# Attention products 0 to 3 of the second softmax one step later, and GpSimd's residuals behind the last query update

## What was changed

TensorE issues `attend(0)` to `attend(3)` one step later, and `attend(4)` right behind `attend(3)` in step 15. VectorE's gated results and statistics of the first tiles follow by one step. GpSimd adds the residuals one step later as well, so the residual of tile 0 now stands behind the last query update (step 12), and that of tile 3 in step 15; that of tile 4 stays in step 15, behind `inv_std`.

```diff
 GpSimd
                     if b == 0 and s >= T:
                         wait(pool, nmax_ready, b, s + 1)
                         split_ffn(s - T)
+                    if s >= 10:
+                        attn_const(b, s - 10)
+                    if s >= 12:
+                        attn_residual(b, s - 12)
                     if s == UNITS - 1:
                         inv_std(b, 2)
-                    if s >= 10:
-                        attn_const(b, s - 10)
-                    if s >= 11:
-                        attn_residual(b, s - 11)
+                        attn_residual(b, TH)
 VectorE
                     if s == UNITS:
-                        attn_gated(b, s - T - 4)
                         tile_stats(b, TH - 1)
+                        attn_gated(b, TH)
                     if s >= 2 and not (s - 2 < T and by_dma(b, s - 2)):
                         prob_low(b, s - 2)
                     if s == UNITS - 1:
+                        attn_gated(b, TH - 1)
                         row_max(b, s)
...
                     if s == UNITS:
                         norm_apply(b, 2)
-                    if s >= T + 3 and s != UNITS - 1:
+                    if T + 4 <= s < UNITS - 1:
+                        attn_gated(b, s - T - 4)
+                    if s >= UNITS:
                         attn_gated(b, s - T - 3)
...
-                    if UNITS - TH <= s < UNITS - 1:
-                        tile_stats(b, s - UNITS + TH)
+                    if UNITS - TH < s < UNITS:
+                        tile_stats(b, s - UNITS + TH - 1)
 TensorE
-                    if s >= T + 3:
+                    if T + 4 <= s < UNITS:
+                        attend(b, s - T - 4)
+                    if s >= UNITS - 1:
                         attend(b, s - T - 3)
```

## The computation

```python
h = layernorm(x) * (1 + ca) + sa
Q, K, V = split(h @ c_attn_w + c_attn_b)
base_A = softmax(Q[:, :, :128] @ K[:, :, :128].T * SCALE)      # first softmax
cam = tanh((base_A @ V[:, :, :128]) * gate)                    # changes the queries
A = softmax(Q @ K.T * SCALE + cam @ K[:, :, :128].T * (SCALE * w))   # second softmax
x = x + ga * ((A @ V) @ c_proj_w + c_proj_b)                   # the attention products
h = layernorm(x) * (1 + cb) + sb
x = x + gb * (gelu(h @ proj1.T + b1) @ proj2.T + b2)           # the FFN
```

## Where the time went without the edit

| what | value |
|---|---|
| time, median of 3 runs | 299.72 us |
| the profiled execution: its time | 298.67 us |
| its span | 296.8 us |
| TensorE busy | 291.6 us (98%) |
| VectorE busy | 220.3 us (74%) |
| ScalarE busy | 161.6 us (54%) |
| GpSimd busy | 142.7 us (48%) |
| granted TensorE clock, mean | 0.999 |

### Its profile

One profiled execution on the slowest core, in us unless ns is written; L12 is line 12 of the kernel. 1 busy time (PEld: TensorE's weight loads), 2 busy tenths in 40 slices (PEclk: granted clock), 3 DMA queues, 4 the chain that ended last, 5 costly groups with the idle time before them and its releaser, 6 DMA issues.

```text
span 296.8 us, 4825 instructions
## 1 busy us (share of the span) xinstructions
PE 291.6 (98%) x1720; PEld 258.6 (87%) x1720; DVE 220.3 (74%) x431; ACT 161.6 (54%) x272; POOL 142.7 (48%) x185
## 2 busy tenths in 40 slices
PE   8999999999999999999999999999999999999995
PEld 7898988999988998888888888889998999888885
DVE  4796768787689989778975687697768995946632
ACT  2665766763443448616933686656443445924920
POOL 3435837497776548049033141564263145325523
PEclk9999999999999999999999999999999999999999
DMA  6991163358654000461231023346676200041002
GB/s 210 376 375 33 33 181 103 110 161 255 171 196 141 2 1 2 128 192 35 73 107 35 3 70 116 99 135 157 205 222 188 88 0 4 21 122 53 18 0 73
DMA packets 23864, 33.36 MB, mean 112 GB/s; under 512 B 2464, under 2 KB 19616, under 8 KB 23840
## 3 DMA queue, kind: packets, MB, share of 16 engines
q1 hardware_dynamic: 23840, 33.05, 36.7%
HBM read 18.89 MB, written 13.63 MB: 110 GB/s over the span
## 4 chain that ended last, share of the span: by engine, by line
PE 66%; DVE 14%; ACT 6%; DMA 5%; issue 4%; POOL 2%; SPq 2%; DVEq 0%; ACTq 0%; POOLq 0%
PE a_ps L1411 9%; PE s_ps L210 8%; PE s_ps L212 7%; PE s_ps L211 7%; PE a_ps L210 7%; PE a_ps L212 7%; PE a_ps L211 6%; DVE nmax L956 5%; DMA f32s<-turned 4%; PE a_ps L1410 4%; ACT prob L713 4%; DVE pt_lo L950 3%; DVE t_ps L934 2%; SPq L397 2%; PE s_ps L1188 2%
## 5 line engine op out<-in xcount | busy, mean ns | idle before, releaser
L713 ACT ACTIVATE prob<-s_ps,nmax 128x1024 f32<-128x1024 f32 x32 | 35.7, 1117 | 48.8 <-DVE nmax L956 46.9
L956 DVE TENSOR_REDUCE nmax<-s_ps 128x1 f32<-128x1024 f32 x32 | 38.9, 1215 | 5.9 <-PE s_ps L212 5.9
L698 ACT ACTIVATE pt_hi<-t_ps 128x512 fp32r<-128x512 f32 x60 | 33.8, 598 | 16.3 <-DVE t_ps L934 10.1
L1411 PE MATMUL a_ps<-w_two,pt_hi 128*128 128x512 f32 x120 | 41.7, 396 | 0.0
L950 DVE TENSOR_TENSOR pt_lo<-t_ps,pt_hi 128x512 fp32r<-128x512 f32 x60 | 38.5, 683 | 2.6 <-ACT pt_hi L698 2.0
L210 PE MATMUL s_ps<-k_hi,q_hi 128*128 128x512 f32 x96 | 37.8, 394 | 0.0
L212 PE MATMUL s_ps<-k_hi,q_lo 128*128 128x512 f32 x96 | 37.5, 391 | 0.0
L211 PE MATMUL s_ps<-k_lo,q_hi 128*128 128x512 f32 x96 | 37.5, 391 | 0.0
L210 PE MATMUL a_ps<-v_hi,pt_hi 128*128 128x256 f32 x128 | 36.4, 285 | 0.6 <-DVE pt_lo L950 0.5
L212 PE MATMUL a_ps<-v_hi,pt_lo 128*128 128x256 f32 x128 | 35.8, 280 | 0.0
L211 PE MATMUL a_ps<-v_lo,pt_hi 128*128 128x256 f32 x128 | 35.7, 279 | 0.0
(11 more groups left out here) (179 smaller groups left out, 750.6 us busy)
## 6 DMA issues: line engine op xcount, KB each, us to landing
turned<-prob SPq DMA_DIRECT2D x72, 128.0 KB, 2.4
f32s<-turned SPq DMA_DIRECT2D x16, 512.0 KB, 3.7
xn<-turned SPq DMA_DIRECT2D x6, 512.0 KB, 3.2
w_raw<-w_t SPq DMA_DIRECT2D x2, 1024.0 KB, 12.2
turned<-xn SPq DMA_DIRECT2D x16, 128.0 KB, 2.4
out<-x_all SPq DMA_DIRECT2D x16, 128.0 KB, 1.7
x_all<-x SPq DMA_DIRECT2D x3, 512.0 KB, 9.5
wmod_raw<-wmod SPq DMA_DIRECT2D x1, 1024.0 KB, 8.9
```

The costliest lines, as they stand in the source:

```text
L698: A(pt_hi[:, (u // 2) % 2, 4 * g:4 * g + 4, (u % 2) * P:(u % 2 + 1) * P], p_bank(b, u, g)[:, :].rearrange("p (t n) -> p t n", n=P), ACT.Co ...
L713: A(dst, src, ACT.Exp, bias=nmax[:, u:u + 1], accum_out=rsum[:, u:u + 1]).then_inc(exp_ready, 1)
L956: V.tensor_reduce(nmax[:, u:u + 1], s_ps[u % 2][:, :], AX.X, ALU.max, negate=True).then_inc(nmax_ready, 1)
L1411: last = M(o[:, :].rearrange("p (v n) -> p v n", v=2), gt_hi[:, c, n], w2_two[:, :, c, :], start=c == 0, stop=c == HC - 1)
```

## On the chip

Change in run time: +1.0%.

The changed kernel takes 302.38 us (median of 15 runs, 300.75 to 304.17) where the kernel before takes 299.58 us (median of 15, 298.62 to 300.62). The ratio is 1.0105, with a 95% interval of 1.0088 to 1.0122: it is slower by 2.8 us, or 1%. Medians are of all executions of a kernel; ratios compare those in the faster of the chip's two states alone, so a ratio is not exactly the quotient of two medians.

What follows compares the result with a forecast made beforehand. The prediction took TensorE, busy for 98% of the span, to bound the kernel. It summed 299.7 + 2.9 (batch 0) - 0.2 (batch 1), and a little off for less GpSimd-VectorE contention, to 302.3 us, between 300.9 and 303.5.

Steps and rivals of the forecast that it cites:

- The mechanism: Batch 0, step 15: tile 3's residual behind wait, split and constant; low halves of unit 14 start near 104.8, not 101.90.
- the last maximum would end near 99.7: Batch 0, VectorE: the last row maximum ends as before, near 99.7, as VectorE is nearly full there.
- all moves by 2.9 us: Batch 0, behind product 6: normalisation, gated product 5 and low halves of unit 15 keep their order, all 2.9 us later.
- Batch 1: No weight split there, residual in time, VectorE's order within 0.3 us of before; 0.2 us gained.
- the 0.67 us of product 2 in batch 0: Second softmax: TensorE's wait before product 2 is won by later products, but only lengthens the wait before product 6.
- strongest way to the other side: VectorE, no longer slowed by GpSimd, catches up behind the standstill; both early gaps vanish; ends near 299.0 us.

## Review

### Why the prediction was right in sum, and where its steps missed

The main cause of the loss is one residual: in batch 0 the change puts GpSimd's residual of tile 3 behind the wait for the last row maximum and behind the last FFN weight split. VectorE, which needs that residual for the norm's statistics before it makes the low halves of unit 14, stood still for 3.15 us, and TensorE, which needs the low halves, for 3.16 us ahead of product 6. With that residual and the constant in front of it moved ahead of the wait and the split, and all the rest of the change kept, the kernel took 299.16 us, a ratio of 0.997 to before (0.994 to 1.000); with the residual behind the split as the only difference from the kernel before, it took 301.25 us (1.0056, from 1.0036 to 1.0077); the whole change took 302.38 us (1.0105).

Step by step, as the prediction put it:

- The mechanism, that the residual stands behind wait, split and constant and that VectorE's step 16 opens with the statistics that need it: right. From the end of the last maximum to the start of the low halves of unit 14 it took 4.84 us in the changed kernel (100.91 to 105.75) and 2.02 us before (99.88 to 101.90), so 2.82 us more; 2.9 were forecast.
- That the last maximum would end near 99.7, as before: missed. Before, it ended at 99.88 (98.67 and 1.21 us), so 99.7 was already 0.2 us too early, and in the changed kernel it ended at 100.91. In all five traces the last maximum of batch 0 starts 16.0 to 16.2 us after the landing of the DMA trip of units 10 and 11, whatever the order: 82.66 and 98.67 before, 83.58 and 99.70 in the changed kernel, 83.12 and 99.29 with the residual moved ahead of the split, 82.88 and 99.00 with nothing but the residual late, 81.61 and 97.70 with nine idle matmuls put into TensorE's wait. VectorE is idle for no more than 0.9 us of that stretch before and after, so the landing sets the time of the maximum. Whether the change has a part in when the trip lands is open: the landings of the three kernels with the later products lie on both sides of the others.
- That everything behind the wait keeps its distance, so that all moves by 2.9 us: missed. In the profiled executions the low halves of unit 14 start 3.85 us later, product 6 starts 3.23 us later, as it had about 0.6 us to spare before (3.85 less 3.23), and the low halves of unit 15 start 3.00 us later (109.11 against 106.11), as the four normalisations took 1.77 us instead of 2.62. In the executions at full clock the kernel took 301.23 us (median of 5), 1.65 us over before, where the forecast had about 2.6. No trace shows one of these five, so where the 0.95 us between went is open. One candidate is known: the forecast took its distances from a profiled execution that ran 0.91 us below the median of its kernel, and added them to the median.
- The granted clock was not in the sum at all, and this is the step that failed. While TensorE waited, the clock fell to 0.50 (1.2 GHz) and stayed there from about 106.4 to 113.2; product 6 took 5.30 us instead of 3.08. Ten of 15 executions lost clock, and their median is 302.84 us, 1.6 us over the other five. The clock is enough to account for that: most of the ten had a mean of 0.994, and 0.006 of a span of 300.6 us is 1.8 us of TensorE's work, an estimate. With nine idle matmuls put into the wait the clock stayed full in 11 of 12 executions, and the loss was 0.95 us instead of 2.8; that is a little less than the 1.65 us of the executions at full clock, which the interval of this loss, 0.1 to 1.9 us, takes in. The Trainium skill ("TensorE: Matmul & The Clock Gate", Part 1: The HAM clock gate) says that the half-rate state is the default and that activity lifts it; the trace agrees, since the fall to 0.50 comes 2.4 us after the last transpose had ended (103.93) and the rise to 1.00 comes under matmuls, at about 113.2.
- Batch 1, forecast as 0.2 us won: 0.46 us in the two profiled executions, as there is no weight split in the way. It does not hold for every execution: in the trace of the kernel with the residual moved ahead of the split, TensorE waited 1.10 us in batch 1 for a gated result that stood behind a late DMA landing. That the 0.67 us of product 2 in batch 0 would be of no use was right: TensorE came 0.33 us earlier to a wait that was longer by as much.

So the 302.3 us forecast met 302.38, but by two misses of opposite sign, and that they cancel is luck: the stall without the clock is worth 1.65 us and not about 2.6, and the lost clock adds the rest, about 1.2 us in the median.

The forecast's strongest way to the other side was that VectorE would catch up and the kernel end near 299.0. It did catch up 0.85 us, by the shorter normalisations (3.85 us late at unit 14, 3.00 at unit 15), which was far from enough.

### What to carry to other kernels

When work is moved to a later step on one engine, look at what now stands in front of it in that engine's order, and at who needs its result: here 0.7 us of work moved by one step stopped VectorE for 3 us, as the wait for the last maximum and a 2 us job that nobody was waiting for had come before it. Put the short operation that others wait for ahead of the long one that none waits for; that order alone turned a loss of 2.8 us into a gain of about 0.6 (ratio 0.997, 0.994 to 1.000). On an engine that sets the pace, a new wait can cost more than its length, because the granted clock may fall in it: read the clock in the windows behind the wait, and the spread of the runs.

### What the runs showed of the hardware

- In a TensorE gap of 4.19 us from start to start (102.89 to 107.08, with the transposes in it) the granted clock fell to half in the profiled execution of the changed kernel, and in one of 2.62 us (103.41 to 106.03, only the residual late) it did not; the clock then came back at about 113.2, after some 6 us of matmuls at half clock. The changed kernel lost clock in ten executions and kept it in five, and the kernel before lost it in three of 28, so the loss is not a constant of the code.
- Nine matmuls of 512 columns into an unread bank took 2.15 us (103.02 to 105.17); with them in the wait, 11 of 12 executions had a mean clock of 0.998 or above, against 5 of 15 without.
- VectorE's operations can last longer beside GpSimd's. The addition of epsilon to 128x4 values took 0.93 us before (101.06) and 1.01 us with the residual ahead of the split (101.61), both times ending with the GpSimd operation under way (101.99 against 101.97, 102.62 against 102.59), and 0.17 us in the changed kernel (105.27), where GpSimd was idle. Four normalisations took 2.62 us before, with GpSimd at work for about 2.1 us of them, and 1.77 us in the changed kernel, with about 1.0 us.
